# A fused tokenizer, attention and expert kernel: 196 dummy matmuls in 40 small groups in place of 77 in 12

### What is the reference?

```python
h = tokens(x, W)              # edge pad, patches of 16 at stride 8, real FFT, one linear layer
h = concat([h, txt], axis=1)  # 1024 + 128 tokens of 64 channels, batch of 2
h = h + attn(layernorm(h))    # linear attention: k2, q2 squared and normalized, kv = k2^T v, out projection
h = h + ffn(layernorm(h))     # rmsnorm, causal attention (4 heads, 2 kv heads, rope), rmsnorm,
                              # router over 8 experts, top 2, silu-gated expert MLPs of width 170
```

### Which lines change?

Only the string ORDER changes. With the `keep` items taken out, it is the same sequence before and after; all that differs is where dummies stand and how many there are. In the order of the string:

| stretch of the order | groups before | dummies | groups after | dummies |
|---|---|---|---|---|
| start up to `bb.0` | 1 (4) | 4 | 6 (12, 4, 4, 8, 12, 8) | 48 |
| `bb.0` up to `w_out.0` (norms, projections, most of the attention) | 9 (15, 7, 4, 2, 7, 9, 2, 1, 1) | 48 | 25 (4 each, one of 8) | 104 |
| `w_out.0` to the end | 2 (19, 6) | 25 | 9 (4, 4, 4, 4, 4, 12, 4, 4, 4) | 44 |

In the whole string the items run from the token embedding to the experts. The start of the diff, and a stretch around `w_out.0`:

```diff
-    tap.0 a_stats.0 prep_qk.0 tap2.0 tok_copy.0 tap.1 tok_turn.0 tap2.1 tok_place.0 wvo.0 tok_turn.1 a_turn.0 prep_mask.0 a_rstd.0 tok_copy.1 a_qk.0
-    keep.0.4 bb.0 a_kr.0 a_norm.0 a_turn.1 wvo_copy.0 cen.0 tok_place.1 prep_id.0 a_qk.1 a_bias.0 prep_ln1.0 a_xT.0 a_turn.2 a_stats.1 a_rstd.1 a_kv.0
-    a_square.0 a_stats.2 a_qk.2 keep.1.15 a_norm.1 a_kv.1 a_turnq.0 a_rstd.2 a_r.0 a_norm.2 scale.0 a_xT.1 scale.1 a_fourth.0 a_n2.0 scale.2 bb_copy.0
-    a_r.1 scale.3 keep.2.7 a_r.2 a_n2.1 a_kr.1 a_bias.1 scale.4 a_square.1 high.0 a_kv.2 keep.3.4 high.1 kv_out.0 a_n2.2 a_turnq.1 a_xT.2 scale.5
...
-    max.8.2 weigh.0.2 row_max.8.2 weigh.1.0 weigh.1.1 scale.6 weigh.1.2 exp.1.4 weigh.1.3 weigh.1.4 low.3 exp.1.5 row_split.2 weigh.1.5 high.5 row_turn.2
-    w_out.0 score.2.0 score.2.1 y_copy.0 row_put.2 high.6 score.2.2 score.2.3 y_copy.1 score.2.4 exp.2.0 score.2.5 exp.2.1 exp.2.2 score.2.6 low.4 own_d.0
...
+    keep.0.12 tap.0 a_stats.0 prep_qk.0 tap2.0 tok_copy.0 tap.1 keep.1.4 tok_turn.0 tap2.1 tok_place.0 keep.2.4 wvo.0 tok_turn.1 a_turn.0 prep_mask.0 a_rstd.0
+    keep.3.8 tok_copy.1 keep.4.12 a_qk.0 keep.5.8 bb.0 a_kr.0 a_norm.0 a_turn.1 wvo_copy.0 cen.0 tok_place.1 prep_id.0 keep.6.4 a_qk.1 keep.7.4 a_bias.0
+    prep_ln1.0 a_xT.0 a_turn.2 a_stats.1 a_rstd.1 keep.8.4 a_kv.0 a_square.0 keep.9.4 a_stats.2 a_qk.2 keep.10.4 a_norm.1 a_kv.1 keep.11.4 a_turnq.0 a_rstd.2
+    a_r.0 a_norm.2 scale.0 a_xT.1 keep.12.4 scale.1 a_fourth.0 a_n2.0 scale.2 bb_copy.0 a_r.1 keep.13.4 scale.3 a_r.2 a_n2.1 a_kr.1 keep.14.4 a_bias.1 scale.4
+    a_square.1 high.0 a_kv.2 keep.15.8 high.1 keep.16.4 kv_out.0 a_n2.2 a_turnq.1 a_xT.2 scale.5 a_fourth.1 a_rq.0 keep.17.4 b_mix.0 keep.18.4 a_turnq.2
...
+    score.2.1 y_copy.0 row_put.2 high.6 keep.32.4 score.2.2 score.2.3 y_copy.1 score.2.4 exp.2.0 score.2.5 keep.33.4 exp.2.1 exp.2.2 score.2.6 low.4 own_d.0
+    keep.34.4 scale.7 score.2.7 w_out.1 exp.2.3 score.2.8 low.5 weigh.2.0 weigh.2.1 exp.2.4 exp.2.5 w_rs.0 weigh.2.2 w_x2.0 weigh.2.3 weigh.2.4 weigh.2.5
+    weigh.2.6 exp.2.6 w_x2.1 weigh.2.7 w_norm.0 weigh.2.8 exp.2.7 w_ft.0 w_out.2 keep.35.4 exp.2.8 w_norm.1 w_rs.1 w_route.0 y_copy.2 w_x2.2 w_fT.0 w_ft.1
```

More of the change, by code:

```diff
@@ L109 @@
[L109 to L116, removed]
@@ L117 @@
-    exp.1.0 score.1.1 max.8.0 row_max.7.1 score.1.2 max.8.1 b_ropeq.2 exp.1.1 row_max.8.0 score.1.3 score.1.4 exp.1.2 row_max.8.1 score.1.5 exp.1.3
-    max.8.2 weigh.0.2 row_max.8.2 weigh.1.0 weigh.1.1 scale.6 weigh.1.2 exp.1.4 weigh.1.3 weigh.1.4 low.3 exp.1.5 row_split.2 weigh.1.5 high.5 row_turn.2
-    w_out.0 score.2.0 score.2.1 y_copy.0 row_put.2 high.6 score.2.2 score.2.3 y_copy.1 score.2.4 exp.2.0 score.2.5 exp.2.1 exp.2.2 score.2.6 low.4 own_d.0
-    scale.7 score.2.7 w_out.1 exp.2.3 score.2.8 low.5 weigh.2.0 weigh.2.1 exp.2.4 exp.2.5 w_rs.0 weigh.2.2 w_x2.0 weigh.2.3 weigh.2.4 weigh.2.5 weigh.2.6
@@ L121 @@
[L121 to L124, removed]
@@ L125 @@
-    hidden.9 gate.7 silu.8 weight.0 silu.9 combine.5 combine.6 gate.8 weight.1 hidden.10 gate.9 combine.7 add.0 silu.10 combine.8 hidden.11 gate.10
-    combine.9 weight.2 gate.11 weight.3 combine.10 add.1 combine.11 silu.11 add.2 weight2.0
+    keep.0.12 tap.0 a_stats.0 prep_qk.0 tap2.0 tok_copy.0 tap.1 keep.1.4 tok_turn.0 tap2.1 tok_place.0 keep.2.4 wvo.0 tok_turn.1 a_turn.0 prep_mask.0 a_rstd.0
+    keep.3.8 tok_copy.1 keep.4.12 a_qk.0 keep.5.8 bb.0 a_kr.0 a_norm.0 a_turn.1 wvo_copy.0 cen.0 tok_place.1 prep_id.0 keep.6.4 a_qk.1 keep.7.4 a_bias.0
@@ new lines @@
+    prep_ln1.0 a_xT.0 a_turn.2 a_stats.1 a_rstd.1 keep.8.4 a_kv.0 a_square.0 keep.9.4 a_stats.2 a_qk.2 keep.10.4 a_norm.1 a_kv.1 keep.11.4 a_turnq.0 a_rstd.2
+    a_r.0 a_norm.2 scale.0 a_xT.1 keep.12.4 scale.1 a_fourth.0 a_n2.0 scale.2 bb_copy.0 a_r.1 keep.13.4 scale.3 a_r.2 a_n2.1 a_kr.1 keep.14.4 a_bias.1 scale.4
+    a_square.1 high.0 a_kv.2 keep.15.8 high.1 keep.16.4 kv_out.0 a_n2.2 a_turnq.1 a_xT.2 scale.5 a_fourth.1 a_rq.0 keep.17.4 b_mix.0 keep.18.4 a_turnq.2
+    kv_sum.0 b_mix.1 kv_end.0 a_q2.0 prep_ffn.0 keep.19.4 b_h1.0 b_turn.0 a_square.2 b_mix.2 high.2 b_hl.0 b_stats.0 a_fourth.2 a_kr.2 b_rq.0 a_rq.1 b_turn.1
@@ new lines @@
+    a_rq.2 kv_rsqrt.0 a_end.0 keep.20.4 b_h1.1 high.3 b_hl.1 a_end.1 a_end.2 b_projk.0 b_stats.1 b_projq.0 b_h1.2 b_rr.0 keep.21.4 b_hqT.0 b_hl.2 b_turn.2
+    b_hT.0 b_rqc.0 keep.22.4 b_projk.1 b_hT.1 b_rr.1 b_rq.1 keep.23.4 b_hqT.1 keep.24.4 a_q2.1 a_bias.2 b_projk.2 b_projq.1 b_turnq.0 b_qs.0 a_q2.2 b_rr.2
+    keep.25.4 b_stats.2 b_hT.2 b_ropek.0 b_qs.1 b_turnk.0 b_rqc.1 b_ropek.1 b_va.0 keep.26.4 low.0 b_turnk.1 b_rq.2 b_putq.0 keep.27.4 low.1 b_va.1 max.0.0
+    b_putk.0 b_hqT.2 b_ropek.2 b_rqc.2 b_projq.2 row_max.0.0 max.1.0 b_putk.1 row_max.1.0 max.2.0 b_turnq.1 b_turnk.2 row_max.2.0 max.3.0 b_tab.0 max.4.0 b_va.2
@@ new lines @@
+    b_qs.2 max.4.1 b_putq.1 row_turn.0 keep.28.4 b_turnq.2 b_putk.2 row_split.0 max.5.0 max.5.1 row_max.3.0 score.0.0 row_max.4.0 row_max.4.1 row_max.5.0
+    row_max.5.1 low.2 score.0.1 max.6.0 max.6.1 b_tab.1 score.0.2 weigh.0.0 b_ropeq.0 high.4 b_tab.2 row_put.0 row_split.1 weigh.0.1 b_putq.2 exp.0.0 row_turn.1
+    max.7.0 row_max.6.0 exp.0.1 keep.29.4 exp.0.2 row_max.6.1 own_rs.0 b_ropeq.1 row_max.7.0 max.7.1 keep.30.4 row_put.1 score.1.0 exp.1.0 score.1.1 max.8.0
+    row_max.7.1 score.1.2 max.8.1 b_ropeq.2 exp.1.1 row_max.8.0 score.1.3 score.1.4 exp.1.2 row_max.8.1 score.1.5 exp.1.3 max.8.2 weigh.0.2 row_max.8.2
@@ new lines @@
+    weigh.1.0 weigh.1.1 scale.6 weigh.1.2 exp.1.4 weigh.1.3 weigh.1.4 low.3 exp.1.5 row_split.2 weigh.1.5 high.5 row_turn.2 w_out.0 keep.31.4 score.2.0
+    score.2.1 y_copy.0 row_put.2 high.6 keep.32.4 score.2.2 score.2.3 y_copy.1 score.2.4 exp.2.0 score.2.5 keep.33.4 exp.2.1 exp.2.2 score.2.6 low.4 own_d.0
+    keep.34.4 scale.7 score.2.7 w_out.1 exp.2.3 score.2.8 low.5 weigh.2.0 weigh.2.1 exp.2.4 exp.2.5 w_rs.0 weigh.2.2 w_x2.0 weigh.2.3 weigh.2.4 weigh.2.5
+    weigh.2.6 exp.2.6 w_x2.1 weigh.2.7 w_norm.0 weigh.2.8 exp.2.7 w_ft.0 w_out.2 keep.35.4 exp.2.8 w_norm.1 w_rs.1 w_route.0 y_copy.2 w_x2.2 w_fT.0 w_ft.1
@@ new lines @@
+    high.7 keep.36.12 w_fT.1 w_rs.2 keep.37.4 w_route.1 keep.38.4 early.0 w_ft.2 w_top.0 w_fT.2 silu.0 early.1 w_norm.2 hidden.0 w_top.1 early.2 w_best.0
+    w_route.2 gate.0 r_init.0 hidden.1 silu.1 hidden.2 low.6 r_init.1 hidden.3 low.7 silu.2 gate.1 silu.3 hidden.4 w_top.2 gate.2 w_exp.0 hidden.5 gate.3 silu.4
+    hidden.6 hidden.7 gate.4 silu.5 combine.0 combine.1 w_exp.1 gate.5 combine.2 w_best.1 combine.3 silu.6 silu.7 combine.4 hidden.8 r_init.2 w_exp.2 w_best.2
+    gate.6 hidden.9 gate.7 silu.8 weight.0 silu.9 combine.5 combine.6 gate.8 weight.1 hidden.10 gate.9 combine.7 add.0 silu.10 combine.8 hidden.11 gate.10
@@ L127 @@
+    combine.9 weight.2 keep.39.4 gate.11 weight.3 combine.10 add.1 combine.11 silu.11 add.2 weight2.0
 """
```

### Where does the old version spend its time?

How to read it: one execution, slowest core, us unless ns; L and a number is a source line. 1 busy time by engine, 2 the same in 40 slices (tenths; PEclk the granted TensorE clock), 3 DMA queues, 4 the chain that set the end, 5 groups by cost and what they waited for, 6 DMA issues and landing times.

```text
span 100.3 us, 1897 instructions; the slowest of 8 cores (97.9 to 100.3 us)
## 1 busy us (share of the span) xinstructions
PE 90.6 (90%) x654; PEld 73.5 (73%) x654; DVE 56.3 (56%) x247; ACT 42.0 (42%) x105; POOL 34.9 (35%) x68
## 2 busy tenths in 40 slices
PE   4966999838999999999999999999999989999960
PEld 1265666436789887999999777658787769999960
DVE  0002000799852803697665398829467668989751
ACT  4000003446384405443404453448799449813300
POOL 7920000002062492041433391062341368600840
PEclk9999999997555555555555555559999999999996
DMA  1999999983300000000000000000000000000000
GB/s 25 199 313 298 298 312 161 209 164 126 113 30 0 0 0 0 7 0 10 20 0 0 0 0 13 0 0 10 20 0 3 7 0 0 0 7 0 0 0 29
DMA packets 2073, 5.95 MB, mean 59 GB/s; under 512 B 1088, under 2 KB 1184, under 8 KB 1680
## 3 DMA queue, kind: packets, MB, share of 16 engines
q1 hardware_dynamic: 2064, 5.84, 22.5%
HBM read 5.61 MB, written 0.07 MB: 57 GB/s over the span
## 4 chain that ended last, share of the span: by engine, by line
PE 48%; DMA 16%; DVE 14%; ACT 10%; issue 3%; POOL 3%; SPq 2%; POOLq 1%; DVEq 0%
DMA small<-in_w_small 16%; PE bank L849 7%; PE bank L1015 4%; ACT PR L533 4%; PE bank L974 4%; PE bank L952 4%; PE bank L918 3%; PE bank L929 3%; PE bank L1051 3%; POOL R L428 3%; PE bank L931 3%; PE bank L938 2%; PE bank L1034 2%; PE bank L961 2%; PE bank L909 2%
## 5 line engine op out<-in xcount | busy, mean ns | idle before, releaser
L881 PE MATMUL bank<-X,G 128*64 128x256 f32 x64 | 9.3, 455 | 0.9 <-DMA X<-in_x 0.9
L722 DVE TENSOR_REDUCE MXC<-bank 128x1 f32<-128x512 f32 (+3 forms) x15 | 7.8, 551 | 3.5 <-PE bank L1015 2.3
L849 PE MATMUL bank<-zeros 128*128 128x128 bf16 x77 | 9.1, 278 | 0.0
L368 POOL TENSOR_TENSOR K2R<-QK,st 128x192 f32<-128x192 f32 x3 | 1.5, 506 | 21.8 <-DVE st L640 21.8
L533 ACT ACTIVATE PR<-bank,bias 128x384 f32<-128x384 f32 (+2 forms) x18 | 8.0, 524 | 2.6 <-PE bank L1036 1.6
L356 POOL TENSOR_TENSOR WL<-WR,WH 128x341 fp32r<-128x341 f32 x8 | 7.2, 906 | 4.7 <-ACT WH L452 4.7
L881 PEld LDWEIGHTS bank<-X,G 128*64 128x64 f32 x64 | 5.8, 166 | 3.7 <-issue 1.6
L1081 PE MATMUL bank<-FT,WH 128*114 128x288 f32 (+5 forms) x30 | 8.1, 302 | 0.1
L554 ACT ACTIVATE SI<-bank,bias 114x288 f32<-114x288 f32 (+1 forms) x12 | 5.7, 502 | 5.5 <-PE bank L1081 5.4
L1124 PE MATMUL bank<-W,HH 114*96 114x64 f32 (+2 forms) x78 | 7.6, 252 | 0.0
L1081 PE MATMUL bank<-FT,WL 128*114 128x288 f32 (+5 forms) x30 | 7.6, 281 | 0.0
(11 more groups left out here) (177 smaller groups left out, 217.5 us busy)
## 6 DMA issues: line engine op xcount, KB each, us to landing
X<-in_x SPq DMA_DIRECT2D x2, 1088.0 KB, 9.3
WR<-in_w_exp SPq DMA_DIRECT2D x2, 682.2 KB, 18.1
W<-in_w SPq DMA_DIRECT2D x1, 684.0 KB
cst<-in_consts SPq DMA_DIRECT2D x1, 452.0 KB, 13.4
small<-in_w_small SPq DMA_DIRECT2D x1, 403.0 KB, 15.9
Wt<-in_w_tok SPq DMA_DIRECT2D x1, 315.0 KB
HO<-H SPq DMA_DIRECT2D x3, 24.0 KB, 1.9
DO<-D SPq DMA_DIRECT2D x3, 24.0 KB, 1.9
```

What stands on the lines that cost most here:

```text
L722: ve.tensor_reduce(MXC[:, t, i:i + 1], bank[banks["max", t, i][0]][:, 0:w], AX.X, ALU.max, negate=True).then_inc(z["s_max"], 1)
L849: pe.matmul(unread[:, 0:P], zeros[:, 0:P], zeros[:, 0:P], start=True, stop=True)
L881: ins = pe.matmul(dst[C * h:C * h + C, 0:half * NPATCH], G[:, i, :], X[:, b, q, half * h:half * h + half, j:j + NPATCH], start=(i == 0), s ...
```

### How fast was the old version?

| | before |
|---|---|
| time, median of 3 | 101.31 us (101.13 to 101.95) |
| profiled execution, span of its slowest core | 100.3 us (all cores 97.9 to 100.3) |
| granted TensorE clock, mean of a core | 0.751 to 0.793 |
| TensorE matmul busy | 90.6 us (90%), 654 matmuls |
| VectorE, ScalarE, GpSimd busy | 56.3, 42.0, 34.9 us |
| the 77 dummy matmuls | 9.1 us busy |

### What happened to the run time?

New time over old: 0.861, so faster.

The changed kernel is faster: the ratio of its time to that of the kernel before is 0.861, 95% interval 0.855 to 0.868. Against 101.37 us (median of 5) that is 87.3 us. Two of its five executions took 86.88 and 87.90 us; the other three took 93.8 to 95.7 us with two or four cores of one die at a mean clock of 0.83 to 0.84, and stand outside the ratio.

What follows compares the result with a forecast made beforehand. TensorE was taken to set the pace to about 68 us, at half clock from 23.5 us. Real work 21, dummies 6.4 and new waits 6 us make 33 for 44 us; the 11 us saving was cut to 7: 94 us, range 89 to 106.5.

Steps and rivals of the forecast that it cites:

- The cause: 24 to 68 us, TensorE pacing at half clock: extra dummy activity holds the clock; faster by over 1% given 0.55.
- the size of the saving: Half-clock stretch, 24 to 68 us: 33 us in place of 44 would save 11 us, of which 7 us were taken.
- The first term: Saving cut from 11 to 7 us, as some of eight cores will fall to half clock for a part.
- The second term: Stretch from 24 to 68 us: an estimated 6 us of new waits, as VectorE's busy share rises with faster TensorE.
- the opposite case: Clock falls as before: 56 added dummies cost 6.0 us, 19 behind 68 us up to 1.2 us; slower 0.38.
- The other side's argument: Hole at 20 us waits for VectorE, so it stays and the clock falls: about 107 us; slower by over 1% 0.38.
- A sign that was misread: Between 25 and 65 us a full TensorE did not bring the clock back; taken to speak for the slower case.
- dummies in waits for transfers are free: Ahead of the weights' arrival: dummies there stand in waits for transfers and cost next to nothing.

### Why was the prediction wrong in its size, and what was right?

**The cause: right.** The prediction said that the extra dummies could keep TensorE from falling to half clock in the stretch that it paces. That is the whole gain. Before, every core of the profiled execution ran at a granted clock of 0.50 from between 20.5 and 24.2 us to between 64 and 68 us; after, all eight have a mean clock of 0.977 to 1.000, and the stretch from the second tile group's transposes to its first scores went from 44.0 to 28.4 us. Leaving the changed kernel's 148 later dummies in and putting back only the kernel before's 4 dummies ahead of `bb.0` lost it all: 106.9 us. In one execution of that same program the cores that held the clock ended at 84.7 and 85.7 us and the one that lost it at 104.7 us, so it is the clock and not the order or the banks that makes the difference. Leaving out all 77 dummies of the kernel before gave 100.87 us.

**The step that failed: the size of the saving, in two terms.** The forecast was 11 us for a clock that holds, cut to 7 us because "some will fall to half for a part", hence 94 us with a lower end of 89 us. The measured 87.3 us (ratio 0.861) is below the range.

The first term is the discount of 4 us for cores that fall. In the two executions that the ratio rests on no core has a mean clock below 0.971, and in the profiled one none falls between 13 and 80 us. Partial losses do exist, and their price was guessed about right: with the sparse start (4 dummies ahead of `bb.0`) and the 148 later ones five cores of the profiled execution lost the clock for 7 to 14 us and ended 3 to 7 us behind the two that held it (88.8 to 91.3 against 84.7 and 85.7 us). With all 196 dummies in the small groups it didn't happen. Where the later dummies are sparse, a lost clock is mostly gone for long: with the 48 early dummies and the kernel before's 73 behind them a core ended at 82 to 86 us or mostly at 95 to 100 us (19 of 48 cores above 94 us), the slowest of eight decides, and the kernel took 100.3 us.

The second term is the 6 us of new waits. The sum for the 44 us at half clock (24 to 68 us) was 21 us of real work, 6.4 us of dummies and 6 us of new waits, 33 us. The chain after has in that stretch 6.1 us of dummies, 2.8 us off TensorE (35.86 to 38.32 us, layer norm statistics on VectorE and ScalarE, and 0.35 us of issue) and 19.5 us of real work on TensorE, 28.4 us. The chain before had 5.4 us of dummies and 3.0 us off TensorE there already (57.68 to 60.72 us, VectorE's row maxima), which leaves 35.6 us of work at half clock. So the work shrank to 0.55, and the waits did not grow at all: one went and one came. Work and waits together were forecast at 27 us and took 22.3 us. The prediction had read all 38.9 us as work and added 6 us for a VectorE that gets fuller; VectorE did get fuller, from 62% to 88% of the stretch, but it set the pace for 1.7 us of the 28.4 us only. That dummies stand in what would have been gaps, and that the order gives VectorE work of other tile groups meanwhile, would explain it; no run shows which.

With these terms the saving is 15.6 us in the stretch. The tail behind gives back 1.0 us, which the prediction counted (as up to 1.2 us) only in the opposite case and left out of its own sum, and 0.5 us is lost ahead of the stretch, so that the profiled span went from 100.3 to 86.1 us.

**The other side's argument: true as a price, false in its premise.** It said that the hole at 20 us waits for VectorE, so it would stay, the clock would fall, and about 107 us would result. The kernel with the sparse start and the many later dummies measured exactly that, 106.9 us. But what keeps or loses the clock is not decided in the hole alone, and 28 dummies stand right behind the transposes that end it, where there were 4. The wait of those transposes for VectorE did stay on some cores (core 6: 0.99 us idle before, 0.95 us after); what the dummies fill is the wait for the next copy behind them. On core 6 TensorE was 0.44, 0.51 and 0.34 busy in the three microseconds from 18 us before, and its clock fell in the third, at 20.5 us; after, it was 0.20, 1.00 and 1.00 busy and held the clock.

**A sign that was misread.** The prediction took the observation that a full TensorE did not regain the clock between 25 and 65 us as a sign against holding it. That a core at half clock stays there does not say that a core at full clock falls: with the sparse start and the dense later dummies a core either kept the clock (84.7 us) or, once it had fallen, sat at 0.50 until 69 us (104.7 us). Nor is the clock always gone for so long. Five other cores of that execution had it back by 38 us, as did one core of the kernel with all 196 dummies but in larger lumps (lost at 27 us, back at 37 us).

**Right: dummies in waits for transfers are free.** Taking the first 20 out left 87.70 us, ratio 0.864 (0.859 to 0.868), no difference that can be measured.

**The gate.** The Trainium skill, "TensorE: Matmul & The Clock Gate", Part 1, says that the gate has two levels and that its window of observation is free-running, so that the point of a transition moves from run to run. The traces agree: the same stretch shows 0.50 or 1.00 and little else for long, and in one execution of one program with the sparse start, core 4 fell at 22 us and core 6 did not, with 1.35 and 1.33 us of 2 busy just before; in the kernel before the fall came at 20.5 to 24.2 us, by core.

### What carries over to other kernels?

Where TensorE paces a stretch and the granted clock stands at 0.50 although it is full, look back to what preceded the fall: here 24 more dummies (62 ns each) around one hole, followed by a few in every short stretch of the next 10 us, were worth 14 us. Judge such a layout by every core in every execution, since the clock is held or lost per core and the slowest counts: a layout that held it on 25 of 48 cores took 100.3 us, one that held it on 32 of 32 took 87.7 us. Dummies in a stretch that stays at half clock are dear, so a half-done layout can be slower than none (106.9 against 100.9 us). And before adding up what a faster TensorE will wait for, subtract the waits that the chain has there already: here 3.0 us of the 44 us were not TensorE's before, and 2.8 us after.

### What did the runs show of the hardware that was not expected?

- The loss is uneven between cores running the same program at the same time: with the 48 early dummies and the kernel before's 73 behind them one to seven of eight cores kept the clock.
- A core that has lost the clock can be full and not regain it. Core 5 of that kernel was 2.00 of 2 us busy in every window from 26 to 40 us and stayed at 0.50 from 27 us on, while core 0, with the same work at 1.00, was down to 1.64 to 1.86 of 2 us in the windows from 32 to 38 us and kept it. The two are not equally active, though: at full clock core 0 got through 17 to 19 matmuls in each of these windows, core 5 through 12 to 15. So the runs don't show by themselves that regaining needs more than keeping.
- With dense dummies a lost clock can come back. With the 148 later dummies five of six fallen cores had it back by 38 us; in the profiled executions of the kernels with 73 or none there, all 18 cores that stood at half clock at 30 us had it back at 59 us or later.
- The kernel without any of the 77 dummies took 100.87 us and was no slower than the one with them (ratio 0.994, 0.990 to 0.999), although one runs its experts at full and the other at half clock: 5.1 us of dummies at 107 ns had eaten that gain.
